# Another static order of the stages of four pairs of graphs

## The diff under test

Only the list `ORDER` is another one; it holds the same stages of the same pairs, and no operation, buffer or semaphore differs. `RANK`, from which the waits take their counts, follows the list. The beginning and the end of both lists:

```diff
-    masks.0 x0.0 W0.0 Wq.0 x0.1 wh_0.0 wh_1.0 wh_0.1 wh_1.1 g0b.0 g0c.0 g0a.0 g0b.1 pt0.0 g0c.1 g0a.1 av0.0 Wk.0 Wv.0 n0.0
-    x0.2 Wo.0 pt0.1 n0b.0 Wh.0 xr.0 x0.3 x1T.0 wh_0.2 av0.1 wh_1.2 n0.1 q.0 k.0 n0b.1 wh_0.3 v.0 g0b.2 wh_1.3 g0a.2 Wout.0
-    g0c.2 pt0.2 g0a.3 x1T.1 w1.0 av0.2 q.1 n0.2 v.1 g0b.3 n0b.2 stq.0 g0c.3 s0.0 s1.0 w2.0 k.1 x1T.2 e0.0 xr.1 p0.0 pt0.3 q.2
-    av0.3 W3.0 n0.3 k.2 n0b.3 o0.0 s0.1 e1.0 e0.1 v.2 s2.0 p0.1 p1.0 s1.1 x1T.3 o1.0 e1.1 e2.0 stk.0 q.3 o0.1 p2.0 s3.0 k.3
-    s2.1 s0.2 e2.1 p1.1 s1.2 v.3 o2.0 e0.2 o1.1 e3.0 e1.2 p0.2 s3.1 p3.0 stq.1 e3.1 p1.2 xr.2 p2.1 o0.2 o3.0 p3.1 oT.0 o2.1
-    s0.3 o1.2 s2.2 o3.1 e0.3 s3.2 e2.2 oT.1 s1.3 p0.3 p2.2 e1.3 wo.0 e3.2 o0.3 o2.2 xr.3 stk.1 n1.0 p1.3 p3.2 wo.1 stq.2
-    n1b.0 o1.3 x2.0 s2.3 n1.1 x2T.0 o3.2 e2.3 x2.1 n1b.1 s3.3 er.0 stk.2 oT.2 p2.3 x2T.1 e3.3 g2a0.0 xb.0 g2a1.0 g2b0.0 o2.3
...
-    g3b.0 hh3.1 hT0.2 g3c.0 hT1.2 gx1.3 hh0.2 pt3.0 hT2.2 hh1.2 wh3_0.1 hT0.3 av3.0 hh0.3 hT3.2 out.1 hT1.3 hh1.3 wh3_1.1
-    hh2.2 o3T.0 g3b.1 hh3.2 hT2.3 g3c.1 g3a.1 f1.0 hT3.3 pt3.1 f1h.0 hh2.3 wh3_0.2 out.2 av3.1 wh3_1.2 o3T.1 f2.0 hh3.3 n2.0
-    n2b.0 g3b.2 f1.1 g3a.2 n3.0 n3b.0 g3c.2 wh3_0.3 f1h.1 wh3_1.3 x3T.0 out.3 pt3.2 f2.1 n2.1 av3.2 n2b.1 g3b.3 g3a.3 mm0.0
-    n3.1 g3c.3 o3T.2 pt3.3 n3b.1 mm1.0 av3.3 x3T.1 f1.2 am.0 f1h.2 o3T.3 mm0.1 mm1.1 f1.3 f1h.3 f2.2 n2.2 n2b.2 f2.3 n3.2
-    n2.3 n3b.2 n2b.3 n3.3 x3T.2 n3b.3 n4.0 am.1 n4.1 mm0.2 x3T.3 n4b.0 mm1.2 n4b.1 mm0.3 am.2 mm1.3 n4.2 am.3 n4.3 n4b.2
-    n4b.3""".split()]
+    x0.0 x0.1 masks.0 W0.0 wh_0.0 wh_1.0 Wq.0 wh_0.1 wh_1.1 g0b.0 g0b.1 g0a.0 g0c.0 g0a.1 x0.2 pt0.0 Wk.0 g0c.1 Wv.0 Wo.0
+    av0.0 n0.0 pt0.1 wh_0.2 wh_1.2 x0.3 av0.1 n0.1 g0b.2 n0b.0 xr.0 n0b.1 g0a.2 wh_0.3 wh_1.3 x1T.0 xr.1 x1T.1 Wh.0 q.0
+    g0a.3 g0c.2 pt0.2 q.1 g0b.3 k.0 k.1 av0.2 stq.0 Wout.0 n0.2 v.0 g0c.3 pt0.3 n0b.2 xr.2 w1.0 w2.0 v.1 s0.0 x1T.2 W3.0
+    av0.3 s1.0 e0.0 n0.3 q.2 p0.0 e1.0 n0b.3 k.2 v.2 o0.0 p1.0 x1T.3 s2.0 s0.1 e2.0 o1.0 e0.1 q.3 p2.0 k.3 stk.0 s3.0 p0.1
+    v.3 s1.1 o2.0 s0.2 e3.0 s1.2 o0.1 e1.1 xr.3 e0.2 p3.0 s2.1 e1.2 p0.2 o3.0 e2.1 p1.1 p1.2 o0.2 oT.0 o1.1 s0.3 s3.1 stq.1
+    e0.3 e3.1 s1.3 p2.1 s2.2 o1.2 p0.3 e1.3 wo.0 n1.0 p3.1 n1b.0 o2.1 o0.3 s3.2 e2.2 o3.1 p2.2 oT.1 e3.2 stk.1 s2.3 p1.3
+    x2.0 o2.2 p3.2 stq.2 wo.1 x2T.0 n1.1 o3.2 stk.2 e2.3 o1.3 x2.1 n1b.1 oT.2 p2.3 er.0 x2T.1 wo.2 n1.2 s3.3 er.1 n1b.2 x2.2
...
+    hT3.1 hh2.1 hh3.1 g2d0.2 g2a0.3 g2a1.3 g2b0.3 g2c1.2 g2b1.3 g2c0.3 g2c1.3 wh3_0.0 wh3_1.0 g2d1.2 wh3_0.1 g2d0.3 g2d1.3
+    gx0.2 g3a.0 g3b.0 xb.3 gx0.3 gx1.2 gx1.3 g3c.0 hT0.2 hT1.2 pt3.0 hT0.3 hT1.3 av3.0 hh0.2 hh0.3 wh3_1.1 hh1.2 hh1.3 o3T.0
+    hT2.2 hT3.2 hh2.2 f1.0 f1h.0 g3b.1 g3a.1 hh3.2 g3c.1 hT2.3 hT3.3 hh2.3 hh3.3 f2.0 n2.0 pt3.1 wh3_0.2 n2b.0 wh3_1.2 n3.0
+    av3.1 g3b.2 n3b.0 wh3_0.3 g3c.2 out.1 g3a.2 wh3_1.3 pt3.2 o3T.1 x3T.0 g3b.3 g3a.3 av3.2 g3c.3 f1.1 pt3.3 o3T.2 av3.3
+    f1h.1 f1.2 o3T.3 f1h.2 f2.1 n2.1 f1.3 f1h.3 f2.2 n2.2 mm0.0 mm1.0 n2b.1 n2b.2 n3.1 f2.3 n3.2 n3b.1 n2.3 n3b.2 x3T.1 am.0
+    n4.0 n2b.3 x3T.2 n3.3 mm0.1 out.2 mm1.1 n3b.3 mm0.2 mm1.2 x3T.3 am.1 am.2 n4.1 n4.2 mm0.3 mm1.3 n4b.0 n4b.1 out.3 am.3
+    n4.3 n4b.2 n4b.3""".split()]
```

More of the change, by code:

```diff
@@ L58 @@
-    s2.1 s0.2 e2.1 p1.1 s1.2 v.3 o2.0 e0.2 o1.1 e3.0 e1.2 p0.2 s3.1 p3.0 stq.1 e3.1 p1.2 xr.2 p2.1 o0.2 o3.0 p3.1 oT.0 o2.1
-    s0.3 o1.2 s2.2 o3.1 e0.3 s3.2 e2.2 oT.1 s1.3 p0.3 p2.2 e1.3 wo.0 e3.2 o0.3 o2.2 xr.3 stk.1 n1.0 p1.3 p3.2 wo.1 stq.2
-    n1b.0 o1.3 x2.0 s2.3 n1.1 x2T.0 o3.2 e2.3 x2.1 n1b.1 s3.3 er.0 stk.2 oT.2 p2.3 x2T.1 e3.3 g2a0.0 xb.0 g2a1.0 g2b0.0 o2.3
-    g2b1.0 p3.3 er.1 wo.2 n1.2 stq.3 o3.3 g2a0.1 n1b.2 g2c0.0 g2c1.0 oT.3 g2b0.1 x2T.2 xb.1 stk.3 wo.3 n1.3 g2d0.0 g2d1.0
-    g2a1.1 er.2 n1b.3 g2c0.1 gx0.0 x2.2 g2a0.2 g2b1.1 gx1.0 x2T.3 g2c1.1 out.0 g2a1.2 g2b0.2 xb.2 hT0.0 g2b1.2 er.3 g2d0.1
@@ L63 @@
-    g2c0.2 g2d1.1 hT1.0 hh0.0 g2c1.2 hT2.0 gx0.1 hh1.0 g2a0.3 g2d0.2 g2a1.3 hh2.0 gx1.1 g2d1.2 g2b0.3 hT3.0 hT0.1 hh3.0
-    g2c0.3 g2b1.3 hh0.1 gx0.2 g2c1.3 hT1.1 hT2.1 wh3_0.0 x2.3 wh3_1.0 xb.3 gx1.2 hh1.1 g2d0.3 g2d1.3 hT3.1 gx0.3 g3a.0 hh2.1
-    g3b.0 hh3.1 hT0.2 g3c.0 hT1.2 gx1.3 hh0.2 pt3.0 hT2.2 hh1.2 wh3_0.1 hT0.3 av3.0 hh0.3 hT3.2 out.1 hT1.3 hh1.3 wh3_1.1
-    hh2.2 o3T.0 g3b.1 hh3.2 hT2.3 g3c.1 g3a.1 f1.0 hT3.3 pt3.1 f1h.0 hh2.3 wh3_0.2 out.2 av3.1 wh3_1.2 o3T.1 f2.0 hh3.3 n2.0
-    n2b.0 g3b.2 f1.1 g3a.2 n3.0 n3b.0 g3c.2 wh3_0.3 f1h.1 wh3_1.3 x3T.0 out.3 pt3.2 f2.1 n2.1 av3.2 n2b.1 g3b.3 g3a.3 mm0.0
@@ new lines @@
+    g2a0.0 g2b0.0 x2T.2 e3.3 g2a0.1 g2b0.1 g2a1.0 g2c0.0 g2b1.0 er.2 xb.0 g2c0.1 g2a1.1 g2b1.1 g2c1.0 o2.3 p3.3 g2a0.2
+    g2b0.2 g2a1.2 g2c1.1 g2d0.0 g2d1.0 o3.3 g2d0.1 stq.3 g2d1.1 oT.3 gx0.0 xb.1 gx0.1 gx1.0 gx1.1 wo.3 stk.3 n1.3 n1b.3
+    g2c0.2 hT0.0 hT1.0 hT0.1 x2T.3 out.0 hh0.0 hh1.0 g2b1.2 xb.2 hh0.1 hT2.0 hT1.1 hT3.0 hh1.1 hh2.0 hh3.0 x2.3 er.3 hT2.1
+    hT3.1 hh2.1 hh3.1 g2d0.2 g2a0.3 g2a1.3 g2b0.3 g2c1.2 g2b1.3 g2c0.3 g2c1.3 wh3_0.0 wh3_1.0 g2d1.2 wh3_0.1 g2d0.3 g2d1.3
+    gx0.2 g3a.0 g3b.0 xb.3 gx0.3 gx1.2 gx1.3 g3c.0 hT0.2 hT1.2 pt3.0 hT0.3 hT1.3 av3.0 hh0.2 hh0.3 wh3_1.1 hh1.2 hh1.3 o3T.0
```

## The computation

```python
x = _layernorm(x + _L0_gnn_ref(x, adj, W, a_src, a_dst))            # one GAT head, slope 0.2
x = _layernorm(x + _L1_gnn_ref(x, adj, Wq, bq, ..., Wo, bo))        # attention, 8 heads of 32, masked softmax
x = _layernorm(x + _L2_gnn_ref(x, adj, W_heads, a_heads, W_out, a_out, w1, b1, w2, b2, ...))
    # 4 GAT heads of 256, elu, one GAT layer 1024 -> 256, elu, an FFN, its own layernorm
x = _layernorm(x + _L3_gnn_ref(x, adj, W, b))                       # deg*(x Wi + b) + adj @ (x Wj)
```

## The kernel as it stood

| | |
|---|---|
| time, median of 3 runs | 321.73 us (321.12 to 324.02) |
| span of the profiled execution, slowest core | 318.0 us (all cores: 310.1 to 318.0) |
| PE busy | 235.5 us (74%) |
| DVE busy | 217.2 us (68%) |
| ACT busy | 152.4 us (48%) |
| POOL busy | 102.2 us (32%) |
| mean granted TensorE clock of that core | 0.836 of full speed |

### One profiled run, no edit

How to read it: one execution, slowest core, us unless ns; L and a number is a source line. 1 busy time by engine, 2 the same in 40 slices (tenths; PEclk the granted TensorE clock), 3 DMA queues, 4 the chain that set the end, 5 groups by cost and what they waited for, 6 DMA issues and landing times. The chain is left out here.

```text
span 318.0 us, 4551 instructions; the slowest of 8 cores (310.1 to 318.0 us)
## 1 busy us (share of the span) xinstructions
PE 235.5 (74%) x1536; PEld 219.3 (69%) x1536; DVE 217.2 (68%) x587; ACT 152.4 (48%) x442; POOL 102.2 (32%) x109
## 2 busy tenths in 40 slices
PE   0074335535865899999989899899899999685670
PEld 0074235524765899999989789799799998474440
DVE  0854898795567636434787788667645578987985
ACT  1214501611353736614656469999877833451020
POOL 0400961160127000000141542635535554352432
PEclk9996575955778958555998999999999999999596
DMA  6998000340324434200000000000000000000011
GB/s 160 329 327 301 5 0 2 90 104 5 84 57 102 104 94 104 57 3 0 0 3 0 2 0 4 0 2 0 1 2 0 2 3 0 0 2 1 0 66 66
DMA packets 9255, 16.55 MB, mean 52 GB/s; under 512 B 2064, under 2 KB 4368, under 8 KB 8720
## 3 DMA queue, kind: packets, MB, share of 16 engines
q1 hardware_dynamic: 9232, 16.26, 17.8%
HBM read 8.92 MB, written 1.05 MB: 31 GB/s over the span
## 5 line engine op out<-in xcount | busy, mean ns | idle before, releaser
L364 POOL TENSOR_TENSOR n_ve<-n_mv,eps_t 128x2 f32<-128x2 f32 x20 | 4.0, 199 | 114.5 <-DVE n_mv L753 114.5
L515 ACT ACTIVATE sm<-ps,s1neg 128x128 f32<-128x128 f32 x64 | 22.6, 378 | 13.3 <-DVE s1neg L818 11.6
L402 POOL TENSOR_TENSOR hT_lo<-he,hT_hi 128x512 fp32r<-128x512 f32 x16 | 20.5, 1292 | 18.7 <-ACT hT_hi L574 18.7
L231 PE MATMUL ps<-val_lo,pT_hi 128*128 128x32 f32 x64 | 18.9, 296 | 1.5 <-DVE pT_lo L721 1.5
L233 PE MATMUL ps<-val_hi,pT_hi 128*128 128x32 f32 x64 | 19.7, 308 | 0.0
L232 PE MATMUL ps<-val_hi,pT_lo 128*128 128x32 f32 x64 | 19.7, 308 | 0.0
L231 PE MATMUL ps<-w_lo,xT_hi 128*128 128x258 f32 x16 | 6.3, 394 | 18.1 <-DVEq L690 18.1
L901 DVE SCALAR_TENSOR_TENSOR he<-he,ps 128x512 f32<-128x512 f32 x16 | 11.0, 685 | 12.4 <-ACT he L449 12.4
L231 PE MATMUL ps<-hT_lo,w_hi 128*128 128x256 f32 x64 | 18.5, 288 | 0.0
L231 PE MATMUL ps<-wh_lo,w_hi 128*128 128x256 f32 x32 | 12.1, 379 | 8.3 <-DVE wh_lo L721 8.3
L231 PE MATMUL ps<-w_lo,hT_hi 128*128 128x258 f32 x64 | 18.2, 284 | 0.0
(11 more groups left out here) (235 smaller groups left out, 967.6 us busy)
## 6 DMA issues: line engine op xcount, KB each, us to landing
qs<-xT_hi SPq DMA_DIRECT2D x32, 64.0 KB, 2.0
ks<-kk_hi SPq DMA_DIRECT2D x32, 64.0 KB, 2.0
xt<-in_x_t SPq DMA_DIRECT2D x4, 256.0 KB, 10.8
xn<-in_x_n SPq DMA_DIRECT2D x4, 256.0 KB, 12.1
raw_Wqkvo<-in_weights SPq DMA_DIRECT2D x1, 1024.0 KB, 8.2
att_h<-in_att_rows SPq DMA_DIRECT2D x2, 512.0 KB, 11.1
raw_Wh<-in_weights SPq DMA_DIRECT2D x1, 1024.0 KB, 14.3
raw_Wout<-in_weights SPq DMA_DIRECT2D x1, 1024.0 KB, 17.7
```

Of the source, the lines that this page charges most:

```text
L231: nc.tensor.matmul(dst, a[0], b[1], start=start, stop=False)
L364: nc.gpsimd.tensor_tensor(ve, var, eps_t[:], ALU.add).then_inc(S[n + "_rs"], 1)
L402: nc.gpsimd.tensor_tensor(g.hT[1][:, h], g.he[:, h % 2].rearrange("p (c n) -> p c n", c=C), f(g.hT[0][:, h]), ALU.subtract).then_inc(S["h_ ...
L515: last = nc.scalar.activation(g.sm[:, r], g.bank(u % 2, slice(r * P, (r + 1) * P)), ACT.Exp, bias=g.s1neg[:, u % 2, r:r + 1], scale=SCALE, ...
```

## Measured

New time over old: 0.951, so faster.

The kernel with the new list takes 306.68 us against 321.73 us (medians of 7 runs each), a ratio of 0.951 (95% interval 0.944 to 0.957): 15 us, or 4.9%, faster. The forecast was 314.2 us, 7.5 us off, with a range of 304 to 324; the gain is twice the forecast one.

What follows compares the result with a forecast made beforehand. The static list's order was taken to bound the front, with PE waiting behind DVE's products. First score maximum about 10.5 us earlier, less 2 us for copies and about 1 us for the tail: 7.5 off 321.7, so 314.2 us, range 304 to 324.

Steps and rivals of the forecast that it cites:

- The slack is in front: PE is busy 7.31 us of 20 from 60 to 80 us, but 20.00 of 20 from 140 to 160 us.
- DVE's products of the weights Wh and Wout with the attention vectors make that slack: Before the first scores: Wh's products hold DVE from 37.64 us until x1T's low part at 50.28, Wout's from 62.19 to 72.84.
- The sum: DVE's schedule up to pair 0's first score maximum: maximum about 10.5 us earlier, less 2 and about 1 us, net 7.5 us.
- The low parts of x1T: On DVE, x1T of pairs 0 and 1 goes ahead of Wh; both pairs' low parts are done by 42 us.
- Wout's products, 10.7 us: On DVE, behind q and k of both pairs: Wout's products take 10.7 us and end at 71 us.
- 2 us taken back for PE catching up with the copies that stack q and k: At the scores, PE catches up with the stack copies, 24 copies and about 16 us a pair: 2 us lost.
- 1 us for the tail: At the end, f1 of pair 1 now comes behind the last wh3: about 1 us lost.
- the rival: In the full stretch and tail, PE waits 12 us for ACT and DVE: 326 us; chance of over 1% slower 0.16.

## Afterwards

### Why the forecast had the direction and half the size

The main cause of the 15 us: the new list gets more work out of the tensor engine (PE) and the vector engine (DVE) in the first 70 us, before pair 0's first attention scores. With the new list up to those scores and the old one behind them, the kernel took 305.9 us; with the old list up to them and the new one behind, 319.6 us; the full change took 306.7 us against 321.7. DVE's first maximum of the scores comes at 69.6 us in place of 86.0 (medians of the cores), and 350 matmuls in place of 243.5 have started by 100 us.

- **The slack is in front, and in the saturated middle the list can win little.** Right in time, and shown by those two kernels: with the new front and the old rest, the lead of 13.7 us at the first scores is still 14.9 us at the last matmul of the second layer's output product.
- **DVE's products of the weights Wh and Wout with the attention vectors make that slack.** Half right. PE did wait 8.3 and 7.8 us behind them, and after the change 7.3 and 0 us. But with those two blocks alone moved further back, the kernel took 324.9 us, slower than before: waits of 9.5 and 11.8 us now fell on the low part of q and on pair 2's rows. Moving a block paid only together with work for PE put ahead of it.
- **The sum: pair 0's first score maximum 10.5 us earlier, less 3 us.** This is the step that failed, in its sizes. The maximum came 16.4 us earlier (medians of the cores), and 1.4 us were lost behind it. The sum had DVE start Wh's products by 42 us, end them at about 54, end Wout's at 71 and reach the first maximum at about 76. Over the eight cores it was 39.4 to 41.3, 49.4 to 51.2, 62.9 to 65.0 and 69.1 to 70.9 us. So the start was right within 3 us, and the larger part of the miss lies in the two blocks: Wh's took 10.0 us (12.6 in the sum, 12.1 in the kernel before), and from the end of Wh's to the end of Wout's it took 13.5 to 14.7 us (17 in the sum), since Wout's products lasted 5.6 us on five cores and 7.3 on three, not 10.7. Both lengths had been read where POOL instructions ran beside the products.
- **The low parts of x1T, attention's transposed input, of pairs 0 and 1 by 42 us.** The number was right, and it rests on something that the sum did not name: the new list packs the first layers of the pairs in the first 36 us. PE projects pairs 2 and 3 while pair 0's rows are normalised (a wait of 5.39 us becomes one of 0.91), and 85.5 matmuls in place of 48 have started by 36 us. With this packing taken back and all else new, Wh's products started only at 45.9 to 48.3 us, the first maximum came at 77.2 us, and the kernel took 313.4 us, 7.3 us less than before on the same chip. That this is close to the 7.5 us of the sum is luck: its start was late, its blocks were as short as in the kernel after, and from 100 to 200 us five of its eight cores were granted 0.66 or 0.67 of the full clock, where the median after is 0.74. With the packing and the transposes of both pairs ahead of Wh, and the old order behind, it took 318.0 us, ratio 0.988. So the two parts (both have pair 1's x1T ahead of Wh) make 1.2% and 2.5% alone and 4.9% together: a PE that is ahead at 36 us kept its lead only where the order behind let it pass the two blocks.
- **Wout's products, 10.7 us.** Before, POOL's subtraction for the same weights (4.24 us) ran beside them and stretched one product from 0.42 to 4.375 us. After, it ran earlier and held up a tiny DVE instruction on five cores (3.10 in place of 0.23 us on core 7) or the first product on three (2.1 us), so 2 to 3 us are saved net on DVE. The Trainium skill, "SBUF — State Buffer", section "Who interferes with whom", says that a DVE instruction with two SBUF inputs, or in a mode that uses both ports, contends with a GpSimd instruction that reads SBUF, and that the one that comes second is blocked. The trace agrees: 4.375 us beside 4.24 us of GpSimd. No run moved the subtraction alone, so what it is worth in time is open.
- **2 us taken back for PE catching up with the copies that stack q and k.** The mechanism was right, and larger than the term: on core 7 the scores wait 6.5, 4.0 and 2.9 us for the copies, where before they waited 4.6 and 0.4 us. Pair 0's copies start only 2.9 us earlier (51.6 in place of 54.5 us) and take 15 us to issue; they had ended 11 us ahead of the scores before, and now they are what the first scores wait for. No run took the copies away, so what they cost now is open.
- **1 us for the tail, and the rival, by which pairs side by side leave PE waiting in the full stretch.** Neither is seen in the time: new and old order behind the first scores are within 1 us of each other with the new front (306.7 and 305.9 us), and the old front with the new rest is 0.997 of before. One caution: the two lists can't be cut anywhere. With the new list up to the first wh3 product and the old one behind, the kernel took 322.5 us, all gain lost.

### What to carry to other kernels

When all engines follow one static list, count the work that the busiest engine has started by a fixed time, and do not go by the largest waits alone: moving the two blocks behind which PE waited longest gained nothing, since the wait moved with them. Here it took both halves of the new front: the packing of the first layers with the transposes, and the order around the two blocks, gave 1.2% and 2.5% singly and 4.9% together. Read the length of a block of preparation together with what runs beside it: Wout's products took 10.6 us beside a GpSimd subtraction and 5.6 us without it. A lead won in front can last through a saturated stretch, as the 13.7 us did that were still 14.9 us at the end of the second layer, but only if the list behind runs without new holes: the same front with a seam further back gained nothing. And compare two orders also by the clock that each was granted, as below.

### What the runs showed of the hardware

The order behind the first scores, worth nothing in time, goes with another clock for TensorE. Kernel after, and the kernel with the new front and the old rest, core 7 of both:

```profile
100.00:140.00 40.00, 38.56 (x193) 37.59 (x193) 18.76 (x51) 16.84 (x73) 0.90 (x2) 0.54 0.17 42
```

```profile
100.00:140.00 40.00, 38.94 (x260) 37.73 (x258) 24.30 (x67) 22.87 (x94) 2.17 (x3) 0.74 0.14 36
```

In the kernel after PE was busy 38.56 of the 40 us from 100 to 140 us and was granted 0.54 of full speed there, near the lower of its two levels (1.2 of 2.4 GHz); in the other it was busy 38.94 us and granted 0.74. Ahead of it, from 80 to 100 us, PE was busy 14.58 and 15.60 us at 0.81 and 0.83. From 180 to 220 us both have the full clock. Medians of the eight cores from 100 to 200 us are 0.74 with the new order behind the first scores and 0.87 with the old one. With the old front it is the same way round: 0.70 with the new order behind, 0.82 in the kernel before.

Both spans are within 0.3 us of each other (294.9 and 295.2). From 100 us to the end the kernel after is 7.7 us busier for as many matmuls (176.7 and 169.0 us, 1186 and 1188) and idle that much less. So fewer holes and a lower clock go together here, and about cancel. The cores of one execution show the size of both. The table gives the clock that a core was granted from 100 to 200 us, with its span:

| list | granted clock: span in us, eight cores |
|---|---|
| new front, new rest | 0.68: 304.2, 304.9; 0.73: 298.4, 299.5; 0.75: 297.7; 0.76: 297.5; 0.78: 294.9, 295.5 |
| new front, old rest | 0.78: 304.2; 0.80: 301.6; 0.83: 301.2; 0.86: 298.2; 0.88: 295.2, 295.5, 296.6, 296.6 |
| old front, new rest | 0.66: 317.3, 317.7; 0.69: 312.4, 312.8; 0.71: 311.8, 314.4; 0.73: 313.4; 0.78: 309.5 |
| old front, old rest | 0.79: 317.9; 0.80: 318.0; 0.81: 316.2; 0.82: 316.1; 0.83: 313.9; 0.86: 310.1, 311.2, 311.6 |

At 0.78 the new rest is about 9 us shorter than the old one behind the new front (295 and 304.2 us), and about 8 us behind the old front (309.5 and, at 0.79, 317.9); an estimate from these spans. The lower clock takes this back. Why it is lower with the new order was not tried, so it is open whether an order could have both.
